# Global attention core: exponentials over triples of PSUM banks, causal mask written by TensorE

**Profile.** How to read it: one execution, slowest core, us unless ns; L and a number is a source line. 1 busy time by engine, 2 the same in 40 slices (tenths; PEclk the granted TensorE clock), 3 DMA queues, 4 the chain that set the end, 5 groups by cost and what they waited for, 6 DMA issues and landing times.

```text
span 791.5 us, 12075 instructions
## 1 busy us (share of the span) xinstructions
PE 613.3 (77%) x4620; PEld 346.5 (44%) x4620; DVE 508.0 (64%) x972; ACT 414.3 (52%) x576; POOL 135.2 (17%) x142
## 2 busy tenths in 40 slices
PE   3987997767999997785999899835599947049990
PEld 1446783546887784241222222211333315037770
DVE  8999999797887687685351752246914656105675
ACT  4721111454777777447999999832556616013340
POOL 0100000583100003021000000002300000642654
PEclk9998988769999999785999999958899967569995
DMA  5008003000000005026400000000463100262531
GB/s 187 0 6 162 3 5 120 0 1 0 1 2 0 1 2 241 20 80 206 140 1 1 28 27 1 1 27 0 158 188 97 38 27 0 67 201 80 163 111 33
DMA packets 32425, 48.01 MB, mean 61 GB/s; under 512 B 13479, under 2 KB 18537, under 8 KB 31561
## 3 DMA queue, kind: packets, MB, share of 16 engines
q1 hardware_dynamic: 28737, 36.35, 14.7%
q0 software_dynamic: 3632, 10.90, 4.1%
HBM read 34.70 MB, written 10.34 MB: 57 GB/s over the span
## 4 chain that ended last, share of the span: by engine, by line
PE 48%; DVE 29%; issue 7%; ACT 7%; DMA 3%; POOL 3%; SPq 2%; POOLq 0%; ACTq 0%; DVEq 0%
PE banks L1304 7%; PE banks L1285 6%; ACT work L1337 4%; PE banks L237 4%; PE banks L238 4%; PE banks L239 4%; PE banks L1467 4%; DVE work L309 3%; PE banks L1477 3%; PE banks L1281 2%; DVE work L308 2%; PE banks L814 2%; POOL x_sorted L1556 2%; SPq L1086 2%; PE banks L279 2%
## 5 line engine op out<-in xcount | busy, mean ns | idle before, releaser
L1337 ACT ACTIVATE work<-banks 128x1024 f32<-128x1024 f32 (+2 forms) x192 | 173.4, 953 | 36.0 <-PE banks L1285 34.7
L1285 PE MATMUL banks<-half 32*128 32x512 f32 (+2 forms) x384 | 89.2, 488 | 14.7 <-POOL half L1030 6.7
L1304 PE MATMUL banks<-work,arena 128*32 128x512 f32 (+2 forms) x768 | 97.2, 579 | 2.8 <-DVE work L1374 2.3
L1285 PEld LDWEIGHTS banks<-half 32*128 32x128 f32 x384 | 35.6, 186 | 111.0 <-ACT work L1337 83.6
L1374 DVE TENSOR_TENSOR work<-work,cst 128x1024 f32<-128x1024 f32 x32 | 38.2, 1222 | 65.7 <-ACT work L1337 65.7
L891 ACT ACTIVATE arena<-banks,w_m_b 128x512 f32<-128x512 f32 x80 | 55.2, 690 | 43.5 <-PE banks L239 43.4
L237 PE MATMUL banks<-half 128*128 128x512 f32 x160 | 67.1, 420 | 3.5 <-ACT half L895 2.0
L238 PE MATMUL banks<-half 128*128 128x512 f32 x160 | 64.5, 403 | 0.0
L239 PE MATMUL banks<-half 128*128 128x512 f32 x160 | 64.5, 403 | 0.0
L952 DVE TENSOR_TENSOR arena<-arena,banks 128x512 f32<-128x512 f32 x64 | 44.0, 687 | 24.7 <-ACT arena L891 23.7
L1347 DVE COPY arena<-banks 128x512 f32<-128x512 f32 (+2 forms) x40 | 23.3, 584 | 49.1 <-PE banks L1304 49.1
(11 more groups left out here) (270 smaller groups left out, 1188.9 us busy)
## 6 DMA issues: line engine op xcount, KB each, us to landing
half<-q_parts SPq DMA_DIRECT2D x32, 256.0 KB, 3.8
q_parts<-half SPq DMA_DIRECT2D x16, 256.0 KB, 4.2
arena<-arena SPq DMA_DIRECT2D x64, 64.0 KB, 2.1
arena<-in_rope SPq DMA_DIRECT2D x2, 1536.0 KB, 8.0
half<-k_parts SPq DMA_DIRECT2D x16, 128.0 KB, 2.9
x_sorted<-in_empty SPq DMA_DIRECT2D x1, 1950.0 KB, 13.9
arena<-x_sorted SPq DMA_DIRECT2D x15, 130.0 KB, 3.8
w_m_w<-in_m_w SPq DMA_DIRECT2D x1, 1280.0 KB
```

The lines of the kernel that those rows point to most:

```text
L1285: ins = pe.matmul(bank[kv][:, 0:4 * w].rearrange("p (h q) -> p h q", h=4), k_rows[n][r, b, k0:k0 + 128], q_rows[r, b, :, q0:q0 + w], start ...
L1304: ins = pe.matmul(bank[4 + o % 2][32 * kv:32 * kv + 32, 0:4 * w], vt[n][:, tile, kv, :], p[:, kv % 2 * CH:kv % 2 * CH + 4 * w], start=(kt ...
L1337: act.activation(p, two[hp][:, :, 0:4 * w], ACT.Exp, scale=HD ** -0.5).then_inc(exp_done, 1)
```

**Starting point.**

| | before |
|---|---|
| median of 3 runs | 794.84 us (794.73 to 795.61) |
| profiled execution: its time, its span | 793.35 us, 791.5 us |
| TensorE busy | 613.3 us (77%) |
| VectorE busy | 508.0 us (64%) |
| ScalarE busy | 414.3 us (52%) |
| GpSimd busy | 135.2 us (17%) |
| exponentials of the global core | from 363.7 us to about 511 us of the span |

**Task.**

```python
q = split_heads(x @ wq, H)                      # H = 16, head width 8
latent = x @ w_kv_down
k = split_heads(latent @ w_k_up, KVH)           # KVH = 4
v = split_heads(latent @ w_v_up, KVH)
q, k = (rope(q, BASE_G), rope(k, BASE_G))
q, k = (qk_norm(q), qk_norm(k))
k, v = (repeat_kv(k), repeat_kv(v))
...
scores = jnp.einsum('bhqd,bhkd->bhqk', q, k) / np.sqrt(HD).astype(np.float32)
scores = jnp.where(mask, scores, jnp.float32(-1e+30))
probs = jax.nn.softmax(scores, axis=-1)
return jnp.einsum('bhqk,bhkd->bhqd', probs, v)
...
return merge_heads(sdpa(q, k, v, causal)) @ wo
```

**Modification.** In the global core the scores go through six banks as a ring of two triples, and one exponential covers three banks (1536 columns), so 96 exponentials replace 144; a triple may straddle two units. The two other banks hold the values' sums, alternating by tile, and also take the output projections. On diagonal blocks TensorE first writes the mask, a bf16 product of a constant with the identity that puts -30000 above the diagonal, into each of the 4 banks, and the scores are accumulated on it. VectorE's multiplications with the mask are gone. The local core keeps its scheme in a function of its own, with the waits counted anew.

```diff
+    c[:, K_LATE:K_LATE + 128] = np.where(p[None] > p[:, None], MASKED, 0.0)
...
-        two = [stack.enter_context(nc.psum_tensor(f"banks{i}", [128, 2, CH], f32)) for i in range(4)]
-        bank = [two[i // 2][:, i % 2, :] for i in range(8)]
+        banks = stack.enter_context(nc.psum_tensor("banks", [128, 8, CH], f32))
+        bank = [banks[:, i, :] for i in range(8)]
...
-        ident_b, band_b = (sb(n, [128, 128], bf16) for n in ("ident_b", "band_b"))
+        ident_b, band_b, late_b = (sb(n, [128, 128], bf16) for n in ("ident_b", "band_b", "late_b"))
...
+            pool.tensor_copy(late_b[:, :], const(K_LATE, 128)).then_inc(pads, 1)
...
+        NTR = 4 * UG // 3
...
-        D_VALUES, D_COPY, D_NORM, D_OUT, D_SUM = 1, 2, 5, 9, 10
+        D_VALUES, D_COPY, D_NORM, D_SUM = 1, 2, 5, 10
+
+        def d_sum(n, c):
+
+            return 14 if (n, c) == (0, 1) else D_SUM
+
+        def triple_of(s):
+
+            return s // 3
+
+        def out_bank(c):
+
+            u = {c: u for u, c in chunk_ends(0).items()}[c] + d_sum(0, c) - 1
+            return (units(0)[u][0] if u < UG else len(tiles(0))) - 1
+
+        wo_after = [out_bank(c) for c in range(NCH)]
+
+        def ring(s, n):
+
+            at = CH * (s % 12)
+            return work[:, at:at + n * CH]
+
+        def pe_global(pe):
+            U, TL, done_at = units(0), tiles(0), {}
+            for u, c in chunk_ends(0).items():
+                done_at[u + d_sum(0, c) - 1] = c
+
+            def scores(m):
+                if m == 0:
+                    pe.wait_ge(parts_ready, NIT)
+                if m == 1:
+                    pe.wait_ge(v_copied, 1)
+                if m >= 2:
+                    pe.wait_ge(exp_done, m - 1)
+                late = []
+                for s in range(3 * m, 3 * m + 3):
+                    o, kt = U[s // 4]
+                    if kt == TL[o][2] - 1:
+                        late.append(s)
+                        pe.matmul(bank[s % 6].rearrange("p (h q) -> p h q", h=4), late_b[:, :],
+                                  spread(ident_b[:, :], 1, 4), start=True, stop=False)
+                for s in range(3 * m, 3 * m + 3):
+                    kv, (o, kt) = s % 4, U[s // 4]
+                    b, t, _ = TL[o]
+                    if kv == 0 and kt == 0 and o % per_chunk[0] == 0:
+                        if t == 0:
+                            pe.wait_ge(k_in[b], 64)
+                        pe.wait_ge(q_in[o // per_chunk[0]], 64)
+                    r, q0 = slice(32 * kv, 32 * kv + 32), 128 * t
+                    ins = pe.matmul(bank[s % 6].rearrange("p (h q) -> p h q", h=4),
+                                    k_rows[0][r, b, 128 * kt:128 * kt + 128], q_rows[r, b, :, q0:q0 + 128],
+                                    start=s not in late, stop=True)
+                ins.then_inc(scores_ready, 1)
+
+            def values(u):
+                o, kt = U[u]
+                b, t, nk = TL[o]
+                pe.wait_ge(exp_done, triple_of(4 * u + 3) + 1)
+                if kt == 0 and o >= 2:
+                    pe.wait_ge(osb_ready, o - 1)
+                    if o - 2 in wo_after:
+                        pe.wait_ge(resid_ready, NCH * 2 + wo_after.index(o - 2) + 1)
+                for kv in range(KVH):
+                    ins = pe.matmul(bank[6 + o % 2][32 * kv:32 * kv + 32, :], vt[0][:, NQT * b + kt, kv, :],
+                                    ring(4 * u + kv, 1), start=(kt == 0), stop=(kt == nk - 1))
+                ins.then_inc(pv_done, 1)
+
+            def outputs(c):
+                pe.wait_ge(on_ready, c + 1)
+                pe.wait_ge(osb_ready, wo_after[c] + 1)
+                pe.matmul(bank[6 + wo_after[c] % 2][:, :], wts["g_o"][:, :], o_rows[c % 2], start=True, stop=True)\
+                    .then_inc(wo_ready, 1)
+
+            scores(0)
+            scores(1)
+            u = 0
+            for m in range(1, NTR + 1):
+                if m + 1 < NTR:
+                    scores(m + 1)
+                while u < len(U) and triple_of(4 * u + 3) == m - 1:
+                    values(u)
+                    if u in done_at:
+                        outputs(done_at[u])
+                    u += 1
+            outputs(NCH - 1)
+
+        def act_global(act):
+            for m in range(NTR):
+                act.wait_ge(scores_ready, m + 1)
+                if m >= 4:
+                    act.wait_ge(pv_done, (3 * m - 10) // 4 + 1)
+                b = 3 * (m % 2)
+                act.activation(ring(3 * m, 3).rearrange("p (k c) -> p k c", k=3), banks[:, b:b + 3, :],
+                               ACT.Exp, scale=HD ** -0.5).then_inc(exp_done, 1)
...
+        def pe_local(pe):
+            n = 1
             U, TL, done_at = units(n), tiles(n), chunk_ends(n)
-            wo = wts["g_o" if n == 0 else "l_o"]
+            wo = wts["l_o"]
...
         def dve_core(dve, n):
             U, E, done_at = units(n), ends(n), chunk_ends(n)
-            causal = spread(spread(const(K_CAUS, 128), 1, 4), 1, 2)
 
             def copy_out(u, o):
 
                 at, w = span_of(n, o)
                 dve.wait_ge(pv_done, base_u[n] + u + 1)
-                dve.tensor_copy(osb[o // per_chunk[n] % 2][:, :, at:at + w], bank[4 + o % 2][:, 0:4 * w]
+                dve.tensor_copy(osb[o // per_chunk[n] % 2][:, :, at:at + w], bank[(6, 4)[n] + o % 2][:, 0:4 * w]
                                 .rearrange("p (h q) -> p h q", h=4)).then_inc(osb_ready, 1)
 
             def weigh(c, part):
@@ -1362,21 +1451,18 @@
                 G = NCH * n + c
                 dve.wait_ge(wo_ready, G + 1)
                 dve.wait_ge(x_kept if n == 0 else x_added, NCH)
-                dve.tensor_tensor(X[:, tok(c)], X[:, tok(c)], bank[6 + G % 2][:, :], ADD).then_inc(resid_ready, 1)
-
-            for u in range(len(U) + D_SUM):
+                b = 6 + (G if n else wo_after[c]) % 2
+                dve.tensor_tensor(X[:, tok(c)], X[:, tok(c)], bank[b][:, :], ADD).then_inc(resid_ready, 1)
+
+            sum_at = {u + d_sum(n, c): c for u, c in done_at.items()}
+            for u in range(len(U) + D_SUM + 1):
                 if u - D_COPY in E:
                     copy_out(u - D_COPY, E[u - D_COPY])
-                if n == 0 and u < len(U) and u in E:
-                    for hp in range(2):
-                        dve.wait_ge(exp_done, 2 * u + hp + 1)
-                        v = probs[(2 * u + hp) % RING].rearrange("p (k h q) -> p k h q", k=2, h=4)
-                        dve.tensor_tensor(v, v, causal, MUL).then_inc(masked, 1)
                 for part in range(4):
                     if u - D_NORM - part in done_at:
                         weigh(done_at[u - D_NORM - part], part)
-                if u - D_SUM in done_at:
-                    residual(done_at[u - D_SUM])
+                if u in sum_at:
+                    residual(sum_at[u])
```

More of the change, by code:

```diff
@@ L48 @@
 K_MRE, K_MIM, K_LROW, K_JROW, K_SEL = 1, 2, 3, 36, 68
-K_MEAN, K_HEAD, K_ID, K_CAUS, K_BAND, K_MAGIC, K_N = 72, 200, 328, 456, 584, 712, 745
+K_MEAN, K_HEAD, K_ID, K_CAUS, K_BAND, K_MAGIC, K_LATE, K_N = 72, 200, 328, 456, 584, 712, 745, 873
 P_TOP, P_MAGIC, P_LAST, P_EXPONENT, P_ONE, P_Q, P_TURN, P_QUARTER, P_SIN, P_HALF_SIN, P_RE, P_IM = range(12)
@@ L995, in build @@
         x_kept, x_added = sem("x_kept"), sem("x_added")
-        scores_ready, exp_done, masked, pv_done = (
-            sem(n) for n in ("scores_ready", "exp_done", "masked", "pv_done"))
+        scores_ready, exp_done, pv_done = (sem(n) for n in ("scores_ready", "exp_done", "pv_done"))
         osb_ready, on_ready, wo_ready = (sem(n) for n in ("osb_ready", "on_ready", "wo_ready"))
@@ L1008, in pool_attn @@
             pool.tensor_copy(band_b[:, :], const(K_BAND, 128)).then_inc(pads, 1)
-            pool.wait_ge(pads, 6)
+            pool.tensor_copy(late_b[:, :], const(K_LATE, 128)).then_inc(pads, 1)
+            pool.wait_ge(pads, 7)
             for b in range(B):
@@ L1020, in pool_attn @@
             pool_parts(pool, 1)
-        PADS = 6 + B
+        PADS = 7 + B
         def pool_parts(pool, n):
@@ L1065, in fetch_q @@
                 if n == 1 and c == 0:
-                    sp.wait_ge(scores_ready, 2 * UG)
+                    sp.wait_ge(scores_ready, NTR)
                 for g in range(4):
@@ L1254, in chunk_ends @@
             return {u: o // per_chunk[n] for u, o in ends(n).items() if (o + 1) % per_chunk[n] == 0}
-        D_VALUES, D_COPY, D_NORM, D_OUT, D_SUM = 1, 2, 5, 9, 10
-        def pe_core(pe, n):
+        D_VALUES, D_COPY, D_NORM, D_SUM = 1, 2, 5, 10
[6 more added lines that the diff above has]
+            return (units(0)[u][0] if u < UG else len(tiles(0))) - 1
@@ L1270, in scores @@
                 if u == 0:
-                    if n == 1 and hp == 0:
+                    if hp == 0:
                         for k in range(16):
@@ L1275, in scores @@
                 else:
-                    pe.wait_ge(exp_done, 2 * (base_u[n] + u) + hp - 1)
```

(30 more changed lines are left out.)

**Effect.** Change in run time: -0.62%.

The kernel after takes 791.39 us (median of 9 runs, 788.75 to 793.74) and the kernel before, run beside it, 795.67 us (9 runs, 794.73 to 798.63). The ratio is 0.9938 with a 95% interval of 0.992 to 0.9957: faster, by 4.3 us of the medians.

The account below looks back on a forecast made before the run. TensorE and ScalarE, both nearly full, were taken to bound the global core; TensorE's scores and mask products cancel (148 us), and smaller savings less the low-clock start gain about 3 us: 792 us, between 784 and 800.

Parts of the forecast that it names:

- That TensorE and ScalarE are both nearly full and hand over to each other: Global core, 364 to 514 us: ScalarE busy 137.9 us, TensorE 147.3 us; neither leads alone, a few microseconds lost to waits.
- The forecast's 147.3 us for TensorE before: Global core before the change: TensorE's busy time, 68.9 us of scores plus 78.4 us of values.
- 133 us of exponentials: Global core, ScalarE: 96 exponentials at about 1.38 us each make 133 us, 5 us less than before.
- a fixed part of each instruction that is paid less often: ScalarE's exponentials: 0.83 ns a column above a fixed part; spacing goes from 0.96 us to about 1.38 us.
- The triple: Global core scores on TensorE: three overlapping products estimated at 0.57 us a triple, 55 us in all, 14 us less.
- The strongest way to the other side: Triple's products follow one another, 0.70 us each triple; TensorE 160 us, kernel about 803 us; slower by over 0.2%: chance 0.30.
- The mask products: Global core, TensorE: 64 new products at 0.23 us each, priced at 344 columns, 15 us or somewhat more.
- the 148 of the forecast: TensorE in the global core after the change: 55 us scores, 78 us values and 15 us mask products.
- scores and masks nearly cancel each other: TensorE, global core: 14 us less of scores against 15 us or somewhat more of new mask products.
- The last masking: VectorE's final masking on the chain of the global core, 2.37 us, was to go.
- The start at the low clock: Start of the global core: diagonal blocks come densest where the clock is low, a loss given no size of its own.
- the waits for VectorE's masking: Global core: some microseconds in which values waited for the last masking or for divisions ahead of it would go.

**Why the prediction was right.**

The kernel was forecast at 792 us, between 784 and 800, faster; it took 791.39 us, 4.3 us less than before.

**The main cause.** Neither part of the change was a gain by itself; together they are. Three scores products on different rows of the array run together in 0.50 us, the time that two took before, so the scores fell from 68.9 to 50.1 us; that room takes the mask products, so that TensorE's busy time in the stage stayed (141.0 us before, 140.4 after, overlaps counted once). With the mask in the scores, nothing of VectorE stands between the exponential and the values any more, and ScalarE could keep what the longer exponentials save: they took 133.2 us in place of 137.9, its idle time stayed at 13 to 14 us, and the stage fell from 151.7 to 146.6 us. The runs show it. Mask products with the old pairs: 808.97 us against 796.55, since TensorE had no room that they could use (13.4 us more of busy time made the stage 13.9 us longer). Triples with VectorE still masking: 807.57 us against 796.55, with 18.2 us of TensorE waiting for VectorE in place of 2.3, and a granted clock of 0.83 to 0.91 from 380 to 480 us where the kernel after had 1.00. Both together: 791.39 against 795.67. Triples without any mask: 781.1 against 796.55, so the mask on TensorE still costs 10.1 us of the stage.

**That TensorE and ScalarE are both nearly full and hand over to each other** was right. Without the mask products TensorE is busy 122.7 us, and ScalarE alone sets the pace with 130.2 us in a stage of 136.5; with them TensorE is busy 140.4 us and ScalarE 133.2 in a stage of 146.6. The forecast's 147.3 us for TensorE before was a sum of rows that overlap; counted once it was 141.0 of the stage's 151.7 us.

**ScalarE.** 133 us of exponentials were forecast; 133.2 us were measured. The reason given, a fixed part of each instruction that is paid less often, is only half of it. Four exponentials back to back in the kernel before:

```profile
376.51 3.77 ACT L1337 ACTIVATE work<-banks 128x1024 f32<-128x1024 f32 x4 [0.19 <-PE banks L1285]
```

They took 3.77 us, (3.77 - 1.02) / 3 = 0.92 us apart, 0.90 ns a column; exponentials of 1536 columns ran 1.35 us apart in the kernel without any mask, 0.88 ns a column. By that spacing 144 make 132 us and 96 make 129 us, a difference of 3 us of the 5.3 us by which the stretch from the first exponential to the end of the last became shorter; that the rest lies in the handovers, of which there are fewer, is inferred and not tested. The Trainium skill, "ScalarE: Activation LUTs", section "What ACT_TABLE_LOAD costs", gives 186 ns plus 0.833 ns a column for one instruction and an overlap of about 93 ns back to back; by that I estimate 1466 ns for an exponential of 1536 columns and 1373 ns from one to the next, and the traces agree with a mean of 1462 ns and nearly with 1.35 us.

**The triple.** The forecast estimated 0.57 us a triple and 55 us in all; it took 0.50 us, and 50.1 us in all. The strongest way to the other side, products of a triple one after another at 0.70 us, did not happen. Forced onto one row group a triple took 0.96 us at the full clock, so the other side was there, and the placement on different rows is what avoids it. The Trainium skill, "TensorEngine Tiling (Array Packing)", section "Key Properties", says that different tiles can load weights and multiply in parallel; these two times agree.

**The mask products** are the term that was mis-sized: 15 us "or somewhat more" against 21.1 us. The price was taken from products of 344 columns at 0.23 us; those of 512 columns took about 0.25 us at the full clock (0.75 us for three on the chain) and 0.49 us at the half clock (1.46 us for three), where 8 of the 64 stand; one that stood alone took 0.39 us at the full clock. The 5 us saved on the triples made up for most of it: 50.1 + 78.3 + 21.1 = 149.5 us against the 148 of the forecast. That two misses of opposite sign nearly cancel is luck; that scores and masks nearly cancel each other was the forecast, and it held: counted once, the triples took 18.3 us off TensorE's busy time (141.0 to 122.7 us) and the mask products put 17.7 back.

**The last masking** of 2.37 us on the chain was to go. It went, but won 1.3 us only: in the kernel before its first part had run beside the last exponential, which ended at 512.01 us with the masking from 511.00 to 513.37. The time from the end of the last exponential to the copy of the last tile fell from 2.54 to 1.28 us.

**The start at the low clock** was named as a loss; the first exponential started 1.4 us later than before and the first tile came out 2.6 us later, with a mean granted clock of 0.62 from 362 to 380 us in place of 0.72.

**What the forecast did not see** is how much the two parts need each other. It took the waits for VectorE's masking for a small saving beside the rest. In the old order they were small, since values came one unit behind their exponentials; in the order of triples, values follow at once, and with the same masking the kernel took 11 us more than the one before and 26 us more than triples without any mask, the lower clock included. Issuing the values of every unit one triple later did not help (820.77 us against 797.27): the exponentials then waited 34.9 us for room in a ring of 12 banks. A larger ring, or the lag on diagonal units alone, was not tried, so it stays open whether triples can do with VectorE's masking in another order.

**What to carry to other kernels.**

Before an operation is moved to an engine that is full, look in the same change for what frees that engine: here the mask cost 12 us by itself and was affordable once scores products in threes on different rows of the array cost what twos did. When the grain of a pipeline grows, whatever stood unnoticed between two stages (a masking of 2.4 us) can come onto the path: here the values stood right behind the exponential, and moving them back made the exponentials wait for the buffer. See first which step it stood behind. Price short products at the columns and the clock at which they will run. Busy times of overlapping instructions add up to more than the engine's own (149.5 us against 140.4 here): judge by the latter whether an engine has room.

**What the runs showed of the hardware.**

With all scores products on rows 0 to 31 TensorE showed 20.00 us busy in 20.00 us, and yet its granted clock stayed at 0.50 (1.2 GHz) from 380 to 440 us, while the kernel after, with the same products on different rows, had 1.00 from 380 us on. I had not expected the lower level under an engine that shows no idle time.

At the full clock two scores products of 32 rows on different rows took 0.50 us together, and three as well; with all on rows 0 to 31 three took 0.96 us and six 1.67 us, so each that followed added 0.23 us. At the half clock three took 0.80 us on different rows and 1.64 us on the same ones.
